# Order of VectorE's round in a pipelined linear attention: the combination of the image four ahead moved to the front

**Profiler page.** How to read it: one execution, slowest core, us unless ns; L and a number is a source line. 1 busy time by engine, 2 the same in 40 slices (tenths; PEclk the granted TensorE clock), 3 DMA queues, 4 the chain that set the end, 5 groups by cost and what they waited for, 6 DMA issues and landing times. The chain is left out here.

```text
span 811.4 us, 17553 instructions
## 1 busy us (share of the span) xinstructions
PE 674.2 (83%) x4961; PEld 520.1 (64%) x4961; DVE 530.7 (65%) x1717; ACT 438.3 (54%) x1167; POOL 394.8 (49%) x455
## 2 busy tenths in 40 slices
PE   3796877988888973879999267783899999999996
PEld 1453855566666652558888256663688888888871
DVE  6754865799999986477777479978534333334324
ACT  2231544688888871465555377749444444444435
POOL 4600423467887876155667300010357677766730
PEclk9999896899999996799999699975699999999999
DMA  6200100011111123463332321013011111111209
GB/s 214 60 2 21 7 1 1 14 42 48 48 55 48 51 65 93 123 176 96 87 89 79 104 74 53 1 66 143 19 37 49 44 47 47 47 46 47 50 19 311
DMA packets 45432, 53.16 MB, mean 66 GB/s; under 512 B 9236, under 2 KB 33180, under 8 KB 45089
## 3 DMA queue, kind: packets, MB, share of 16 engines
q1 hardware_dynamic: 35904, 34.41, 14.6%
q0 software_dynamic: 8864, 17.39, 7.0%
q10 hardware_dynamic: 576, 0.27, 0.1%
HBM read 30.33 MB, written 18.43 MB: 60 GB/s over the span
## 5 line engine op out<-in xcount | busy, mean ns | idle before, releaser
L2359 DVE TENSOR_TENSOR f_h<-ps,f_silu 128x512 f32<-128x512 f32 x71 | 49.1, 692 | 121.5 <-ACT f_silu L2310 121.5
L2310 ACT ACTIVATE f_silu<-ps 128x512 f32<-128x512 f32 x71 | 42.4, 597 | 108.9 <-PE ps L2249 108.9
L2195 POOL DMA_INDIRECT d_results<-d_y,d_xg x71 | 71.3, 1004 | 59.5 <-DVE d_y L2365 33.6
L2188 POOL DMA_INDIRECT f_xg<-f_normed,f_gather x71 | 69.0, 972 | 56.0 <-POOLq L1856 32.6
L2195 POOL DMA_INDIRECT f_results<-f_y,f_scatter x71 | 72.1, 1016 | 45.9 <-issue 32.2
L1158 DVE TENSOR_REDUCE negmax<-ps 128x2 f32<-128x512 f32 x128 | 82.3, 685 | 13.2 <-PE ps L985 11.6
L878 ACT ACTIVATE X<-ps 128x512 f32<-128x512 f32 x128 | 69.8, 601 | 28.1 <-PE ps L1004 28.1
L2270 PE MATMUL ps<-f_w_out,f_hT 128*128 x568 | 75.2, 275 | 0.6 <-DVE f_y L2365 0.6
L1791 POOL DMA_INDIRECT d_rows<-d_row_buffers,d_slot x64 | 62.7, 980 | 24.4 <-issue 14.3
L2270 PEld LDWEIGHTS ps<-f_w_out,f_hT 128*128 128x128 f32 x568 | 69.0, 192 | 0.8 <-issue 0.8
L2249 PE MATMUL ps<-f_w_high,f_x_high 128*128 x142 | 50.9, 440 | 0.0
(11 more groups left out here) (368 smaller groups left out, 1909.2 us busy)
## 6 DMA issues: line engine op xcount, KB each, us to landing
d_xg<-d_rows SPq DMA_DIRECT2D x71, 66.0 KB, 1.9
d_row_buffers<-T SPq DMA_DIRECT2D x32, 128.0 KB
f_raw<-in_f_in SPq DMA_DIRECT2D x16, 256.0 KB, 2.9
e_yg<-d_results SPq DMA_DIRECT2D x16, 256.0 KB, 2.7
f_ys<-f_results SPq DMA_DIRECT2D x8, 512.0 KB, 7.5
X<-in_x SPq DMA_DIRECT2D x4, 512.0 KB, 5.7
d_raw<-in_d_in SPq DMA_DIRECT2D x8, 256.0 KB, 2.8
f_w_out<-in_f_out SPq DMA_DIRECT2D x1, 2048.0 KB, 7.5
```

The source lines that it names most:

```text
L2188: nc.gpsimd.indirect_dma_start(xg[:, n % 4, :], None, moe.xn_dram, bass.IndirectOffsetOnAxis(ap=moe.gather[:, n:n + 1], axis=0)).then_inc( ...
L2195: nc.gpsimd.indirect_dma_start(moe.y_dram, bass.IndirectOffsetOnAxis(ap=at, axis=0), y[:, n % RING, :], None, bounds_check=TOK * moe.TOP - ...
L2310: nc.scalar.activation(silu[:, n % 2, :], GATE(n), ACT.Silu).then_inc(silu_ready, 1)
L2359: nc.vector.tensor_tensor(h[:, n % 2, :], UP(n), silu[:, n % 2, :], ALU.mult).then_inc(h_ready, 1)
```

**Old kernel.**

- median of 3 runs: 816.04 us (812.95 to 820.31)
- the profiled execution, time: 813.22 us
- its span on the core: 811.4 us
- busy in the span: PE, DVE, ACT, POOL: 674.2, 530.7, 438.3, 394.8 us
- first load of the layer issued: 456.33 us
- first e_q to last e_q start on DVE: 469.1 to 531.5 us
- last statistics of the layer on DVE: 538.35 us, 0.86 us long
- 493 to 501 us: PE, DVE, ACT busy of 8 us: 5.64, 7.69, 5.94 us

**Computes.**

```python
t = t + _L2_ffn_ref(_ln_t(t), ...)      # the weighted sum of two experts' results for each token
t = t + _L3_attn_ref(_ln_t(t), Wq, Wkv)

def _L3_attn_ref(x, Wq, Wkv):
    q = (x @ Wq.T).reshape(B, N, h, d)
    kv = (x @ Wkv.T).reshape(B, N, 2, h, d)
    k, v = kv[:, :, 0], kv[:, :, 1]
    Q = jax.nn.elu(q) + 1.0
    K = jax.nn.elu(k) + 1.0
    v = v / v_length
    KV = jnp.einsum('nshd,nshv->nhdv', K, v)
    Z = 1.0 / (jnp.einsum('nlhd,nhd->nlh', Q, K.sum(axis=1)) + EPS)
    out = jnp.einsum('nlhd,nhdv,nlh->nlhv', Q, KV, Z) * v_length
```

**Change tried.** DVE's list of stages is put in another order: the combination of the image four ahead is now the first stage of the round, ahead of the shifts. The moments of that image stay where they were, behind the normalisation. The lags, the bodies and the waits are the same.

```diff
-            pipeline(dve, [(-2, shifts), (0, features), (1, sums), (2, normalise), (-4, combine_first), (-4, moments),
+            pipeline(dve, [(-4, combine_first), (-2, shifts), (0, features), (1, sums), (2, normalise), (-4, moments),
                            (3, add_tokens), (4, statistics)], N, 4)
```

**Effect.** Faster: a run takes 0.64% less time than it did.

The changed kernel took 809.62 us in the median of 7 runs (808.0 to 812.07). The kernel before took 814.74 us in 7 runs (812.95 to 820.31). The ratio is 0.9936, with a 95% interval of 0.9908 to 0.9963: 0.6% faster, clear of the interval of that comparison, and outside the range forecast. So the first difference did not come again, and a kernel against itself differs by as much as the two kernels do in the repeats.

What follows compares the result with a forecast made beforehand. The prediction took DVE to bound the kernel where the change acts, running back to back with a 4.51 us round. Its sum was 816.0 - 0.8 + 0.3 = 815.5 us, range 811 to 820.

Steps and rivals of the forecast that it cites:

- DVE bounds the layer, the order of ScalarE and TensorE stays, and no wait moves into the round: In the linear attention's rounds: DVE runs back to back, ScalarE has 0.69 us of slack, so the 4.51 us period nearly stays.
- The rival: ScalarE's chain from the shift exposed to the combination, 12 x 1.25 = 15 us added, 831 us; slower by over 1%: 0.03.
- 0.05 to 0.1 us for each of 12 rounds, 0.8 us in all: Between combination and statistics on DVE: an independent operation behind the combination removes some draining, about -0.8 us over 12 rounds.
- 0.3 lost at the start: At the layer's opening: +0.3 us in the sum for the later first shift, expected 0 us, at worst +1.3.
- the later first features are made up for out of DVE's idle 1.22 and 1.56 us: At the opening: first shift and features come 1.26 us later, recovered from DVE's idle before e_q and e_k.

**Why the prediction was right on the main mechanism and wrong on the number.**

**The main cause.** In the layer, the change makes each of DVE's rounds about 0.125 us shorter where DVE runs without waits: seven rounds took 31.16 to 31.19 us in three profiles of the kernel before and 30.28 to 30.33 us in three of the changed one. The time is saved where the statistics of an image waited on the combination just in front of them in DVE's own queue, 1.29 us from start to start; with an independent operation behind the combination it is 1.16 us. Two runs isolate it. With only the addition put between the combination and its reader, seven rounds took 30.32 us; with both moved to the front together they took 31.21 us. Where the combination stands in the round makes no difference to the period; what stands behind it does.

The same 0.12 us lies between other neighbours of a round, so it isn't peculiar to the combination or the statistics. DVE's timeline of the kernel before:

```profile
499.24 0.42 DVE L1577 SCALAR_TENSOR_TENSOR e_q<-e_q_exp,e_q_pos 128x256 f32<-128x256 f32 x1
499.58 0.42 DVE L1580 SCALAR_TENSOR_TENSOR e_k<-e_k_exp,e_k_pos 128x256 f32<-128x256 f32 x1
499.91 0.29 DVE L1588 TENSOR_TENSOR e_kv<-ps,e_own 128x136 f32<-128x136 f32 x1
500.12 0.16 DVE L1593 TENSOR_SCALAR e_inv<-ps 128x16 f32<-128x16 f32 x1
500.32 0.25 DVE L1595 RECIPROCAL e_inv<-e_inv 128x16 f32<-128x16 f32 x1
500.61 0.49 DVE L1598 TENSOR_TENSOR e_heads<-ps,e_inv 128x128 f32<-128x128 f32 x2
```

The first four don't read each other's results, and each next one starts 0.08 to 0.09 us before the end shown for the one in front. The reciprocal and the heads each read the result in front of them and wait for it by a semaphore, and they start 0.04 us after that end. Whether the semaphore or the data's way through the engine costs this, no run separates.

What the change is worth in the whole kernel is less sure. By its last statistics DVE was 0.7 us ahead in the changed kernel's first profile (81.22 us behind the layer's first load, against 81.73 to 82.06 in three profiles before). In its two others (82.59 and 82.34 us) it was not ahead, because TensorE's clock rose 4 us later and one round at the opening took 5.09 and 5.23 us instead of 3.72. With that difference taken off, my estimate, they would be 0.7 and 1.1 us ahead of the mean before (81.94) as well. The layer as a whole, to the next stage's first operation, took 87.0 us in the mean of three profiles before and 86.1 us after, but this 0.9 us lies wholly behind DVE's last statistics: in three profiles of the kernel before TensorE's clock fell 0.3 us before to 0.5 us after the start of these and the next stage came 4.77 to 5.37 us after that start, while in three of the changed one the clock fell 1.8 to 2.6 us after it and the next stage came 3.94 to 4.13 us after it. What lies in between is the router's last logits, whose groups of four matmuls take 0.61 us at 2.4 GHz and 1.02 us at 1.2 GHz. No run shows whether the change moves that fall. The whole kernel's medians were 809.62 against 814.74 us at first, 5.1 us less, but 813.45 against 812.97 us and 813.63 against 812.74 us when the same two kernels were measured twice more. So the traces give the change some 0.7 to 1.1 us on DVE, the times alone can't resolve it, and the first 5.1 us did not come again.

**Forecast: DVE bounds the layer, the order of ScalarE and TensorE stays, and no wait moves into the round.** Right in the middle of the layer. Before, DVE ran back to back with 4.51 us for a round and ScalarE done 0.69 us before the next shift; after, 4.38 us and 0.55 us. At the layer's end, which the forecast left out, the round behind the last combinations took 3.06 us instead of 2.56, with waits for TensorE in it. The rival, 1.25 us exposed in each of 12 rounds and 831 us in all, did not appear.

**Forecast: 0.05 to 0.1 us for each of 12 rounds, 0.8 us in all.** The right term, sized too small: about 0.125 us in each of the eight rounds from the sixth to the fourteenth shift (1.00 us) and 0.2 us in the rounds of the opening, where DVE also waits, 1.21 us in all. What DVE gained by its last e_q in the first pair of profiles is 0.80 us, against a forecast of 0.5 us net (0.8 won, 0.3 lost at the start). That it equals the 0.8 is luck, for it is another sum: 1.27 us late at the first shift, 1.21 us won over the rounds up to the last combination, 1.29 us won in the round after it, and some 0.5 us lost to waits for TensorE where the pipeline runs empty (1.27 - 1.21 - 1.29 + 0.5 = -0.73 at the last shift). The Trainium skill, page "VectorE: DVE Perf Modes", section "The DRAIN you can't avoid", tells of a chain of copies in which a semaphore after each costs nothing extra, because the next operation waits for the pipe to empty in any case. The trace here differs: from the combination's start to the next operation's it takes 1.28 to 1.30 us with a wait on the result just in front and 1.14 to 1.18 us without it, and the independent next operation starts before the end shown for the one in front. The measurement decides.

**Forecast: the later first features are made up for out of DVE's idle 1.22 and 1.56 us.** Wrong in its mechanism. Those waits stayed at 1.28 and 1.56 us, because what ends them starts from the delayed shift. The 1.27 us came back only where the combinations ended: the next shift followed after 3.22 us instead of 4.51.

**Forecast: 815.5 us, within 811 to 820.** This is the step that failed: its base, and the room it left around that base. It took the median of three runs, 816.04 us, as the base and subtracted 0.5 us of net gain; its lower end left 5 us for everything else. Of the 5.9 us between 815.5 and the measured 809.62 us, 1.3 us are the base, which was 814.74 us once the kernel before had 7 runs; 1.1 us are the layer, which gained 1.63 us between the two profiles and not 0.5, with 0.83 of the 1.63 from the fall of TensorE's clock behind DVE's last statistics; and for the remaining 3.5 us the runs show no cause in the change. They did not come again: the changed kernel gave medians of 813.45 and 813.63 us later. The unchanged one gave 812.97 and 812.74 us beside these, with single runs from 809.28 to 819.23 us, so medians of one and the same kernel lie 2.0 us apart for the unchanged kernel (814.74 and 812.74) and 4.0 us for the changed one (809.62 and 813.63). The forecast had nothing for this but its range, whose lower end lay 5 us under a base that was itself too high. What sets this scatter stays open.

**Where the scatter sits.** In two profiles of the same unchanged program the layer began at 456.33 and at 452.25 us. The two had drifted 1.6 us apart by 33 us, in the convolution (the first wdiag of that stretch at 32.87 and 31.25 us), and 3.7 us apart by 146 us, in the softmax attention (146.00 and 142.32 us). In the layer the granted clock of TensorE rose from 1.2 to 2.4 GHz 13.3 to 15.6 us behind the first load in four executions, and 19.1 to 20.1 us behind it in the four others; between the changed kernel's two first profiles this was worth 1.3 to 1.4 us. All three profiles of the kernel before belong to the early ones, and two of three of the changed kernel to the late. A kernel with its opening as before and only the addition put in between was late too, so a shifted opening isn't needed for it. At the layer's end the clock fell 81.7 to 82.5 us behind the first load in the three profiles before and 83.9 to 85.0 us behind it in the five others, which shortens the router's stretch there. Whether the change makes the late rise or the late fall likelier, and so pays back or adds to its gain, stays open: three profiles of each don't tell. The Trainium skill, page "TensorE: Matmul & The Clock Gate", section "What's actually happening", says that the same kernel gets different numbers of slow matmuls from run to run, by the phase at its start. The changed kernel's profiles agree that it differs (the clock rose 15.6, 19.5 and 20.0 us behind the first load); that the phase decides, no run here shows.

**What to carry to other kernels.**

In a queue that is full, look for operations that read the result of the one right in front of them, and put an independent one between: here it is worth 0.125 us in each full round, and the move next door is as good for the period as one to the head of the round. Moving work ahead of the operation that feeds the other engines delays the pipeline's first item by the length of that work, here 1.27 us, and this returned only when that work ran out, less 0.5 us that the emptying pipeline lost to waits for TensorE. Before a difference of half a per cent is explained, time the unchanged kernel against itself: here that alone gave 0.9971 with an interval that left out 1. And end the measure of a change at the last work of the engine that it touches: the mean layer was 0.9 us shorter, and DVE's last statistics came no earlier (81.94 us before, 82.05 us after, in the mean of three).

**What the runs showed that I had not expected.**

A kernel compared with itself gave a ratio of 0.9971 with an interval that left out 1, and two profiles of it reached the same layer 4.08 us apart. The cost of a dependent neighbour on DVE was very steady against this: 1.28 to 1.30 us from the combination to the next operation with it in three profiles of the kernel before, and 1.14 to 1.18 us without it in three of the changed one. TensorE's clock rose in the layer in two distinct groups of executions, 4.7 to 5.8 us or 9.8 to 10.8 us after its first matmul there (470.4 against 464.61 us in the changed kernel's first profile, 477.0 against 467.18 us in its second), with none in between. At the layer's end the moment of the clock's fall decided 1.4 us, 3.94 to 5.37 us for the same work.
